# More identity products on TensorE in the front of a graph kernel, and new call orders on four engines

**Profile.** The page is one execution under the profiler, slowest core; times in us unless marked ns, Lnnn a source line. Parts: engine busy times, 40 slices in busy tenths (PEclk is TensorE's granted clock), DMA queues, the critical chain, the costliest instruction groups (busy, mean ns, idle before and its releaser), DMA issues.

```text
span 73.7 us, 1742 instructions; the slowest of 8 cores (70.6 to 73.7 us)
## 1 busy us (share of the span) xinstructions
PE 65.0 (88%) x449; PEld 60.1 (82%) x449; DVE 49.6 (67%) x185; ACT 41.6 (56%) x95; POOL 16.6 (23%) x38
## 2 busy tenths in 40 slices
PE   0990899999996899999999999999999999999900
PEld 0990898799995679998999679997999999899800
DVE  1070274619994969999993078999998990446680
ACT  0610451257529998980359989799698600164720
POOL 4945865001979040000650000000000000000000
PEclk9999755599999999999999999999999999999998
DMA  0799989940001507600000000000000022000012
GB/s 0 205 159 268 292 245 343 310 143 0 0 9 20 87 4 93 120 0 13 0 4 0 0 0 0 0 0 9 0 0 0 0 84 71 0 0 0 0 43 103
DMA packets 3034, 4.85 MB, mean 66 GB/s; under 512 B 336, under 2 KB 1872, under 8 KB 3024
## 3 DMA queue, kind: packets, MB, share of 16 engines
q1 hardware_dynamic: 2016, 3.08, 13.8%
q0 software_dynamic: 576, 1.18, 8.2%
q10 hardware_dynamic: 432, 0.47, 2.9%
HBM read 4.21 MB, written 0.52 MB: 64 GB/s over the span
## 4 chain that ended last, share of the span: by engine, by line
PE 70%; DMA 8%; DVE 5%; POOL 4%; issue 4%; ACT 3%; ACTq 1%; DVEq 0%; POOLq 0%
PE bank L442 9%; PE bank L444 9%; PE bank L443 9%; DMA att_sb<-att 8%; PE bank L502 6%; POOL rstd L414 4%; PE bank L599 3%; PE bank L608 3%; PE bank L600 3%; PE bank L522 3%; PE bank L544 3%; PE bank L449 3%; PE bank L556 2%; PE bank L702 2%; PE bank L711 2%
## 5 line engine op out<-in xcount | busy, mean ns | idle before, releaser
L442 PE MATMUL bank<-diffH,w2H 128*128 128x256 f32 x34 | 10.2, 300 | 0.0
L449 PE MATMUL bank<-ident 128*128 128x128 f32 x42 | 8.4, 354 | 2.0 <-POOL ident L359 2.0
L414 POOL TENSOR_TENSOR rstd<-var,minus_half 128x4 f32<-128x4 f32 x4 | 6.2, 1540 | 15.6 <-DVE var L1164 15.6
L443 PE MATMUL bank<-diffH,w2L 128*128 128x256 f32 x34 | 9.6, 282 | 0.0
L444 PE MATMUL bank<-diffL,w2H 128*128 128x256 f32 x34 | 9.6, 282 | 0.0
L449 PEld LDWEIGHTS bank<-ident 128*128 128x128 f32 x42 | 7.3, 257 | 1.9 <-issue 1.9
L442 PEld LDWEIGHTS bank<-diffH,w2H 128*128 128x128 f32 x34 | 6.4, 189 | 0.5 <-issue 0.5
L502 PE MATMUL bank<-maskT,h 128*128 128x258 f32 x16 | 6.0, 527 | 0.8 <-ACT h L918 0.6
L443 PEld LDWEIGHTS bank<-diffH,w2L 128*128 128x128 f32 x34 | 6.4, 189 | 0.2 <-issue 0.2
L444 PEld LDWEIGHTS bank<-diffL,w2H 128*128 128x128 f32 x34 | 6.4, 189 | 0.0
L502 PEld LDWEIGHTS bank<-maskT,h 128*128 128x128 f32 x16 | 3.9, 263 | 2.0 <-issue 1.4
(11 more groups left out here) (177 smaller groups left out, 198.8 us busy)
## 6 DMA issues: line engine op xcount, KB each, us to landing
adjT_sb<-adjT SPq DMA_DIRECT2D x3, 256.0 KB, 9.4
w_raw<-conv SPq DMA_DIRECT2D x1, 576.0 KB, 9.5
w_raw<-conv SPq DMA_DIRECT2D x1, 512.0 KB, 7.2
out<-c SPq DMA_DIRECT2D x4, 128.0 KB, 1.9
ihH<-ih POOLq DMA_DIRECT2D x1, 384.0 KB, 5.3
ihL<-ih POOLq DMA_DIRECT2D x1, 384.0 KB, 4.9
adjT_sb<-adjT ACTq DMA_DIRECT2D x1, 256.0 KB, 7.4
x_sb<-tokens SPq DMA_DIRECT2D x1, 256.0 KB, 7.6
```

The source lines that it names most:

```text
L414: pool.tensor_tensor(result[:, t, b], var[:, t, b], minus_half[:, b], ALU.pow).then_inc(ready, 1)
L442: pe.matmul(result, wH, mH, start=start, stop=False, skip_group_check=shared)
L443: pe.matmul(result, wL, mH, start=False, stop=False, skip_group_check=shared)
L449: pe.matmul(P_hT[0][:, 0:128], ident[:, :], ident[:, :], start=True, stop=True)
```

**Timings so far.**

| what | value |
|---|---|
| median of three runs | 75.49 us (75.08 to 75.8) |
| profiled execution: its own time | 75.3 us |
| its span on the slowest core, core 4 | 73.7 us |
| spans of the eight cores | 70.6 to 73.7 us |
| TensorE busy | 65.0 us, 88% |
| VectorE busy | 49.6 us, 67% |
| ScalarE busy | 41.6 us, 56% |
| GpSimd busy | 16.6 us, 23% |

**Computes.**

```python
h = relu(layernorm(x))
hW = h @ W
e = leaky_relu(hW @ (a1 + a2))[:, :, None]            # one number for each row
att = softmax(where(adj > 0, e, -9e15), axis=2)
x = x + elu(att @ hW)                                 # first layer
h = relu(layernorm(x))
c = relu(bn1(conv1d(h, conv1_w, taps=1)))
x_conv = relu(bn2(conv1d(c, conv2_w, taps=17)) + h)
s = h @ w_se.T + b_se                                 # 3 columns
A = exp(-squared_distances(s)) * adj
x_nmp = A @ relu(h @ w_msg.T + b_msg)
gi = concat(x_conv, x_nmp) @ w_ih.T + b_ih
gh = h @ w_hh.T + b_hh
x = x + gru(gi, gh, h)                                # second layer
```

**Change tried.** It reorders calls on TensorE, ScalarE, VectorE and GpSimd and adds identity products; no function is changed. Counting the calls of the diff, `spare` and `late_spare` rise from 23 to 29 products: five more stand before `attention_weights`, the two behind it are gone, and three more stand after the first two neighbour products. On TensorE `neighbours(0)` moves ahead of `degrees(1)`, and later calls of the convolution and the gates change places. On GpSimd `hh_rest` goes behind `ih_rest`. On ScalarE `front(0)` goes first. On VectorE `statistics(2)`, `moments(2)` and `variance(1)` move ahead of the attended rows.

```diff
...
@@ -429,9 +429,9 @@
             high_weights()
             rstd(1, var0, var0_ready, rstd0, rstd0_ready)
             shifts(2, mv0, rstd0, rstd0_ready, shift0[:, 1], shift0_late)
-            hh_rest()
             rstd(0, var1, var1_ready, rstd1, rstd1_ready)
             ih_rest()
+            hh_rest()
             rstd(1, var1, var1_ready, rstd1, rstd1_ready)
             shifts(2, mv1, rstd1, rstd1_ready, shift1[:, :], shift1_ready)
 
@@ -718,46 +718,52 @@
             spare(1)
             spare(1)
             spare(1)
+            spare(1)
+            spare(1)
+            spare(1)
+            spare(1)
+            spare(1)
             attention_weights()
-            spare(1)
-            spare(1)
             degrees(0)
             spare(1)
+            neighbours(0)
             spare(1)
             degrees(1)
-            neighbours(0)
             neighbours(1)
+            spare(1)
+            project(0)
             tap_sum(0)
-            project(0)
-            project(1)
             tap_sum(1)
             tap_sum(2)
+            project(1)
             tap_sum(3)
-            late_spare(1)
             tap_sum(4)
             spare(1)
+            degrees(2)
+            spare(1)
+            degrees(3)
+            spare(1)
             tap_sum(5)
-            degrees(2)
-            spare(1)
-            degrees(3)
-            spare(1)
             tap_sum(6)
             tap_sum(7)
+            spare(1)
             late_spare(1)
             spare(1)
             spare(1)
             spare(1)
             spare(1)
             spare(1)
+            spare(1)
+            late_spare(1)
             neighbours(2)
             hidden_state(0)
             hidden_state(1)
             project(2)
+            messages(0)
             conv1(0)
             conv1(1)
-            messages(0)
+            messages(1)
             residual(0)
-            messages(1)
             common_high(0, 0, 1)
             common_high(0, 1, 2)
             common_high(0, 2, 3)
...
@@ -1051,11 +1057,11 @@
 
             loads()
             table()
+            front(0)
             attention_weights()
             front(1)
-            front(0)
+            sums_out(0)
             weights(0)
-            sums_out(0)
             sums_out(1)
             far_part(0)
             far_part(1)
@@ -1065,12 +1071,11 @@
             hh_weights()
             front(2)
             conv2_high(1)
+            ih_weights()
             conv2_high(2)
             conv2_high(3)
             conv2_high(4)
-            ih_weights()
             sums_out(2)
-            conv2_high(5)
             weights(1)
             sums_out(3)
             hidden_whole(0)
...
@@ -1403,40 +1409,40 @@
 
 
             ones()
-            constants()
             statistics(0, x_sb, st0)
             statistics(1, x_sb, st0)
+            moments(1, st0, mv0)
             moments(0, st0, mv0)
-            moments(1, st0, mv0)
             variance(0, mv0, var0, var0_ready)
+            constants()
             shifts(0)
             mask(0)
+            scores(0)
             mask(1)
             scores(1)
-            scores(0)
             leaky(0)
+            leads(0)
             kinds(0)
-            leads(0)
             logits(0)
+            statistics(2, x_sb, st0)
             row_shares(0)
-            statistics(2, x_sb, st0)
+            moments(2, st0, mv0)
+            variance(1, mv0, var0, var0_ready)
+            mask(2)
             attended(0)
-            moments(2, st0, mv0)
+            mask(3)
             attended(1)
-            variance(1, mv0, var0, var0_ready)
             grown(0)
-            mask(2)
             grown(1)
-            mask(3)
             residual(0)
             residual(1)
             statistics1(0)
             statistics1(1)
+            kinds(1)
             moments(0, st1, mv1)
-            kinds(1)
             moments(1, st1, mv1)
+            conv2_low(0)
             variance(0, mv1, var1, var1_ready)
-            conv2_low(0)
             scores(2)
             conv2_low(1)
             leaky(1)
...
```

More of the change, by code:

```diff
@@ L720, in _ @@
             spare(1)
-            attention_weights()
             spare(1)
             spare(1)
+            spare(1)
+            spare(1)
+            spare(1)
+            attention_weights()
             degrees(0)
             spare(1)
+            neighbours(0)
             spare(1)
             degrees(1)
-            neighbours(0)
             neighbours(1)
+            spare(1)
+            project(0)
             tap_sum(0)
-            project(0)
-            project(1)
             tap_sum(1)
             tap_sum(2)
+            project(1)
             tap_sum(3)
-            late_spare(1)
             tap_sum(4)
             spare(1)
-            tap_sum(5)
             degrees(2)
@@ L743, in _ @@
             spare(1)
+            tap_sum(5)
             tap_sum(6)
             tap_sum(7)
+            spare(1)
             late_spare(1)
@@ L773, in _ @@
             common_low(0, 3, 4)
+            hidden(0, 0)
             common_low(0, 4, 5)
-            hidden(0, 0)
             conv2_parts(0, 9, 10)
             conv2_parts(0, 10, 11)
+            conv2_parts(0, 11, 12)
             common_low(0, 5, 6)
-            conv2_parts(0, 11, 12)
+            conv2_parts(0, 12, 13)
             common_low(0, 6, 7)
-            conv2_parts(0, 12, 13)
             conv2_parts(0, 13, 14)
@@ L794, in _ @@
             conv2_parts(0, 22, 23)
+            hidden_state(2)
             conv2_parts(0, 23, 24)
-            hidden_state(2)
-            hidden(0, 2)
+            conv2_parts(0, 24, 25)
             distances(0)
+            conv2_parts(0, 25, 26)
             conv1(2)
-            conv2_parts(0, 24, 25)
             messages(2)
@@ L806, in _ @@
             common_high(1, 2, 3)
-            conv2_parts(0, 25, 26)
             common_high(1, 3, 4)
+            common_high(1, 4, 5)
+            common_high(1, 5, 6)
             aggregate(0)
             aggregate(1)
-            common_high(1, 4, 5)
-            features(1)
-            common_high(1, 5, 6)
+            hidden(0, 2)
             common_high(1, 6, 7)
@@ L816, in _ @@
             common_high(1, 8, 9)
+            features(1)
+            nmp_gate(0, 1)
             common_low(1, 0, 1)
+            nmp_gate(0, 0)
             common_low(1, 1, 2)
-            nmp_gate(0, 1)
+            conv2_parts(1, 9, 10)
             distances(1)
-            nmp_gate(0, 0)
+            conv2_parts(1, 10, 11)
+            conv2_parts(1, 11, 12)
+            conv2_parts(1, 12, 13)
             conv_gate_high(0, 0)
+            conv2_parts(1, 13, 14)
+            conv_gate_high(0, 1)
+            conv2_parts(1, 14, 15)
+            common_low(1, 2, 3)
+            nmp_gate(0, 2)
+            common_low(1, 3, 4)
+            conv_gate_low(0, 1)
             conv_gate_low(0, 0)
-            common_low(1, 2, 3)
-            common_low(1, 3, 4)
+            conv_gate_high(0, 2)
             conv_gate_high(1, 0)
-            conv_gate_low(1, 0)
-            conv2_parts(1, 9, 10)
-            conv_gate_high(0, 1)
+            conv_gate_low(0, 2)
             common_low(1, 4, 5)
-            conv_gate_low(0, 1)
-            conv_gate_high(1, 1)
             common_low(1, 5, 6)
             common_low(1, 6, 7)
-            conv_gate_low(1, 1)
[L836 to L852, removed]
+            conv_gate_low(1, 0)
+            conv_gate_high(1, 1)
+            conv_gate_high(1, 2)
+            conv2_parts(1, 15, 16)
+            conv_gate_low(1, 2)
+            conv2_parts(1, 16, 17)
+            conv_gate_low(1, 1)
             conv2_parts(1, 17, 18)
             conv2_parts(1, 18, 19)
+            common_low(1, 7, 8)
+            common_low(1, 8, 9)
             conv2_parts(1, 19, 20)
@@ L857, in _ @@
             conv2_parts(1, 21, 22)
+            aggregate(2)
+            aggregate(3)
             conv2_parts(1, 22, 23)
@@ L861, in _ @@
             conv2_parts(1, 25, 26)
+            residual(1)
             hidden(1, 2)
@@ L868, in _ @@
             conv_gate_low(3, 0)
+            nmp_candidate(3)
             nmp_candidate(2)
@@ L871, in _ @@
             conv_gate_low(2, 2)
-            nmp_candidate(3)
+            hidden_update(2)
             conv_gate_high(3, 2)
-            hidden_update(2)
             conv_gate_low(3, 2)
@@ L1082, in _ @@
             elu(2)
+            residual(0)
+            diff_high(0)
+            conv2_high(5)
             conv2_high(6)
-            diff_high(0)
-            residual(0)
             message(0)
-            conv2_common(0)
             normalise(2, x1, rstd1, shift1, shift1_ready, n1, n1_ready[2])
@@ L1090, in _ @@
             hidden_whole(2)
+            conv2_common(0)
             affinity(0)
@@ L1095, in _ @@
             affinity_high(1)
+            conv2_out(0)
+            hidden_high(2)
+            aggregated(0)
+            diff_high(1)
```

(54 more changed lines are left out.)

**Forecast.** TensorE, almost gapless from the third neighbour product, was taken to set the end: slowest core 73.7 to about 71.2 us, less 0.3 gives 70.9, plus 1.6 beyond the span and 0.2 for late transfers: 72.7 us, range 71.4 to 74.9.

**Outcome.** Run time went down by 3.3%.

| what | before | after |
|---|---|---|
| median, measured side by side | 75.28 us (4 runs) | 73.0 us (4 runs, 72.47 to 73.25) |
| ratio | | 0.9666, 95% interval 0.9578 to 0.9754 |
| profiled execution: its time and span | 75.3 us, 73.7 us | 72.47 us, 70.9 us |
| TensorE products in the trace | 449 | 461 |
| cores under a mean granted clock of 0.98, compared executions | 42 of 136 | 0 of 32 |

An execution is left out of the ratios, and is not among the "compared" ones, when one die ran over 1% longer than the other at a lower clock or when it took over 1.5% more than the same kernel's fastest. A core is said to have fallen when its mean granted clock over the execution is under 0.98, and to have kept its clock otherwise. Of before, 20 executions list span and clock of each core, 17 of them compared; of after, all 4 are compared.

A forecast was written before the change was run, and what follows sets the result against it.

The forecast's parts named there:

- Idle waits cost the clock, and the change fills them: TensorE's front: five identity products fill some 1.1 us before the attention weights; the second mask's 1.82 us wait falls to roughly 0.6.
- The slowest core then ends like core 1, so the clock is worth 2.5 us: End of the slowest core: with both front waits cut to what core 1 bore, 73.7 us falls to about 71.2 us.
- What counts is when TensorE gets to the third neighbour product: TensorE from the third neighbour product on: almost without gaps until 67 us, so reaching it sets the end.
- The earlier variance is worth 0.3 us: Third unit's variance: GpSimd's 2.76 us power may start 0.7 us sooner, shrinking TensorE's 0.97 us wait; counted as 0.3 us.
- A core that bears half the wait keeps its clock: Wait for the attention weights: core 1, waiting about half as long as core 4's 2.04 us, kept the full clock.
- The remaining reorderings count as nothing: The other reorderings lie where TensorE is full already, so they were counted as nothing.
- The way to a slower time: One core still loses its clock and late low hidden-state weights stall TensorE 1 us or more: 76.3 us; over 1% slower, 0.04.

**Why the prediction was right, and where it was not.**

**The time.** A fall from about 75.3 us to 72.7 us was forecast, between 71.4 and 74.9 us; 73.0 us was measured, ratio 0.9666. The slowest core was put at 70.9 us; in the four executions after it was 70.9 to 71.7 us.

**The main cause, as measured.** The whole gain lies in the new order of the front on TensorE, VectorE and ScalarE together, identity products included: with these three lists alone put into the old kernel, up to the third neighbour product, it took 72.31 us, ratio 0.9591. That front does two things. Cores keep their clock there: none of 32 had a mean under 0.98, against 42 of 136 before (in all executions of the kernel with the same front and conv1 ahead of the messages, 2 of 32 fell). And the stretch from the second mask to the third neighbour product falls from about 11.7 us to 10.1 us. TensorE's front without the others' took 76.8 us, so it is not the cause by itself. The others' new front beside TensorE's old front was never run with fitting later lists, and how the gain divides between clock and stretch is not settled.

**"Idle waits cost the clock, and the change fills them": right in the main.** Before, core 4 idled 2.04 us and then took 3.79 us for products that take 1.98 us at full clock; after, that wait is gone and all eight cores of the trace run the front at full clock. The page "TensorE: Matmul & The Clock Gate" of the Trainium skill says in Part 1 that an idle engine is throttled to 1.2 GHz and that activity releases it to 2.4 GHz; the trace agrees, with a granted clock of 0.50 from 10 to 15 us on that core. Of the second mask's wait of 1.82 us roughly 0.6 us was to remain, though 1.82 - 0.9 is 0.9; 1.04 us was measured on the core with the late mask.

**"The slowest core then ends like core 1, so the clock is worth 2.5 us": wrong, this step failed.** With the five identity products alone put in, no core of the 16 compared fell (2 of 32 in all), yet the kernel took 74.82 us, ratio 0.9867. A core that ran these products at full clock needed 73.2 us, because it waited 1.94 us for its second mask and 11.73 us lay behind that. The kernel before shows the same: in 10 of 17 executions its slowest core had kept its clock. Late cores were late for two reasons, the fallen clock and the late mask; I had put all on the clock. The missing part is the order. Putting the first neighbour product back behind the second mask lengthened the stretch by 0.87 us; putting the third unit's variance and the two late masks back lengthened it by 1.26 us and took the kernel to 74.06 us, ratio 0.986. The three identity products added later take back 3 x 0.22 = 0.66 us, which leaves 1.47 us; 11.73 - 10.10 = 1.63 us were measured.

**"What counts is when TensorE gets to the third neighbour product": only in part.** The sum above is one of the stretch, not of the end. After, core 4 got there at 20.57 us and ended at 70.7 us; core 5 got there 0.58 us later and ended at 70.8 us. With the first neighbour product put back behind the mask, the cores that kept their clock ended at a median of 70.3 us although their stretch was longer. So a gain in the end from moving this product is not shown; a gain is shown for the variance and the masks: with them put back, in the same series, the same median was 71.5 us, and the ratio was 0.986 against 0.9666 with intervals apart.

**"The earlier variance is worth 0.3 us": too small and for the wrong wait.** The power on GpSimd fell from 2.76 us to 1.21 us, not only its start moved. But with the variance put back TensorE stood 1.01 us for the third mask, ahead of anything that the power feeds. The two late masks on VectorE had moved with the variance, and it is their wait that the trace shows; the two were not moved one by one.

**"A core that bears half the wait keeps its clock": wrong.** Core 1, which kept its clock before with a wait of 1.09 us, was the yardstick. Core 0 of the same execution fell behind waits of 0.96 and 0.63 us: its second degrees take 0.99 us, at full clock 0.58 us.

```profile
8.03 0.58 PE L487 MATMUL bank<-maskT 128*128 128x2 f32 x4 [0.96 <-DVE maskT L1142]
...
9.79 0.99 PE L487 MATMUL bank<-maskT 128*128 128x2 f32 x4 [0.63 <-DVE maskT L1142]
10.64 3.79 PE L502 MATMUL bank<-maskT,h 128*128 128x258 f32 x8
```

In the kernel with the five alone a core kept full clock after 1.94 us; with the first neighbour product put back, one kept it after 1.80 us and others fell after 1.87 and 1.15 us (these three in an execution left out of the ratios). The length of a single wait doesn't tell who falls.

**"The remaining reorderings count as nothing": wrong in the other direction.** From the first transposes to the first 17-tap product the whole change needed 4.52 to 4.91 us on its eight cores, the front alone 4.20 to 4.43 us. The front alone took 72.31 us and the whole change 73.0 us, with medians of the cores that kept their clock of 70.2 and 70.7 us; the intervals of the two ratios overlap, so the loss in the whole time is likely but not clear of noise. With conv1 ahead of the messages again the 0.45 us came back and 0.69 us of waiting for a low part appeared behind, so that kernel was no faster (ratio 0.9709).

**The way to a slower time** that was named, a late low part of the hidden-state weights, did not come: TensorE shows no wait for it after.

That the time was met is in part luck, as errors offset each other: the clock's share was put too high, the order's too low, and the loss in the later part was left out.

**What to carry to other kernels.**

When eight cores end at different times, look for a late core at full clock before crediting the clock: a late transfer delays a core by what is ordered behind it, whatever the clock. Move work that does not need the late transfer ahead of the wait, which shortened the stretch behind it by 0.87 us here, and then check that the end moves too, as here it did not visibly. Also move the lists of the engines that feed it together, as a new list on TensorE alone made this kernel slower (76.8 us). Split a large reordering by stage and time each: here the front alone took 72.31 us and the whole 73.0 us.

**What the runs showed of the hardware.**

The third unit's power on GpSimd, over 128x4 numbers, takes either about 1.04 to 1.25 us or 2.75 us, with the same operands. It took 2.75 us on six of eight cores before and on all eight with the five identity products alone, and never over 1.25 us after. In between lies one core at 1.75 us, with the variance put back. On core 1 before it ran from 15.34 to 18.10 us while VectorE worked without a gap, with two-input sums and masks until 17.20 us and statistics behind them. The page "SBUF — State Buffer" of the Trainium skill, section "Who interferes with whom", says that VectorE and GpSimd share a port pair under an exclusive lock, that a VectorE instruction with two SBUF inputs takes part in it, and that issue order decides who blocks. That fits the power ending about 1 us after the last sum. Which of the durations comes, and why, no run settles: with only TensorE's front changed, the power took 1.22 us on all eight cores next to the same calls of VectorE, and before, core 0 took 1.22 us and core 4 2.76 us, each 0.31 us behind the start of the variance and next to the same calls.

Five identity products cost about 70.7 - 70.2 = 0.5 us on a core that kept its clock although they stood in front of a wait for a transfer: where the transfer lands early, the wait they would fill isn't there.
